# Per-head attention packed by halves of the array, and experts' weights split once with low halves streamed from DRAM

## The edit

1. Scores: a masked copy of the queries now serves two heads, one in the upper 64 rows and one in the lower 64. Each score matmul has 64 rows and 64 columns of weights, at one of four places of the array, in place of 128 rows and 64 columns. The mask of the queries has half the elements.
2. Mix: the values of each head lie in 32 columns, one half of them zero, so that an even and an odd head add up in the same 32 output rows; the output holds 128 rows without gaps for 8 heads. The output projection then has two blocks of weights in place of four, and the split of its input half the elements. The values' addition is made in two instructions.
3. Experts' weights: the first stage loads each slot's raw weights, rounds the high half into an SBUF tile that stays, subtracts the low half and stores it in DRAM. Later stages load a slot's low half into one of three buffers.
4. GpSimd subtracts the low half of the activations in every slot; before, VectorE did it in 12 of the 18.

```diff
-LOW_BY_POOL = 0, 1, 13, 14, 15, 16
+    lower = nc.dram_tensor("lower", [SLOTS, P, 3 * D], F32)
...
-        wo = pair("wo", [P, OC, D])
+        wo = pair("wo", [P, KD, D])
-        w_raw = sb("w_raw", [P, SLOTS, 3 * D])
-        w13 = [pair(f"w13_{i}", [P, 2 * D]) for i in range(2)]
-        w2 = [pair(f"w2_{i}", [P, D]) for i in range(3)]
+        w_hi = sb("w_hi", [P, SLOTS, 3 * D], F32R)
+        w_raw = [sb(f"w_raw{i}", [P, 3 * D]) for i in range(3)]
+        w_lo = [sb(f"w_lo{i}", [P, 3 * D], F32R) for i in range(3)]
-        qm = [sb(f"qm{i}", [P, HC, P]) for i in range(2)]
-        vw = sb("vw", [P, NWIN, D + HD])
+        qm = [sb(f"qm{i}", [P, HALF_C, P]) for i in range(2)]
+        vw = sb("vw", [P, NWIN, HEADS, PAIR])
-        oT = pair("oT", [P, OC, P])
+        oT = pair("oT", [P, KD, P])
...
 SyncE
+            def load_raw(e):
+                sp.dma_start(w_raw[e % 3][:, :], ins["moe"][:, e, :]).then_inc(raw_in[e % 3], 16)
+            def store_low(e):
+                sp.wait_ge(w_lo_ready, e + 1)
+                sp.dma_start(lower[e, :, :], w_lo[e % 3][:, :].bitcast(F32)).then_inc(lo_stored[e % 3], 16)
+            def load_low(v, e):
+                if not isinstance(v, int) or 18 * v + e >= 3:
+                    sp.wait_ge(y_ps, 36 * v + 2 * e - 4)
+                sp.dma_start(w_lo[e % 3][:, :].bitcast(F32), lower[e % SLOTS, :, :]).then_inc(lo_in[e % 3], 16)
...
+            for e in range(SLOTS):
+                store_low(e)
+                if e + 3 < SLOTS:
+                    load_raw(e + 3)
...
+            for i in range(3):
+                sp.wait_ge(lo_stored[i], 16 * (SLOTS // 3))
+            for e in range(3):
+                load_low(0, e)
+            with sp.Fori(0, BATCH - 2) as v:
+                for e in range(3, SLOTS + 3):
+                    load_low(v, e)
...
 GpSimd
-            def w_low(v, e):
...
+            def w_low(e):
+                pool.wait_ge(w_hi_ready, e + 1)
+                if e >= 3:
+                    pool.wait_ge(lo_stored[e % 3], 16 * (e // 3))
+                pool.tensor_tensor(w_lo[e % 3][:, :], w_raw[e % 3][:, :], w_hi[:, e, :].bitcast(F32),
+                                   ALU.subtract).then_inc(w_lo_ready, 1)
+            def act_low(v, e):
+                hi, lo = act[e % 2]
+                pool.wait_ge(act_hi, 18 * v + e + 1)
+                pool.tensor_tensor(lo[:, :], act_f[:, :], hi[:, :].bitcast(F32), ALU.subtract).then_inc(act_lo, 1)
             def slots(w, v, attn, moe, more):
                 for k in range(SLOTS):
-                    if moe and k + 1 < SLOTS:
-                        w_low(v, k + 1)
-                    if moe and k in LOW_BY_POOL:
-                        take_act_low(pool, v, k)
+                    if moe:
+                        act_low(v, k)
...
+                    if not moe:
+                        w_low(k)
...
 ScalarE
-            def w_high(v, e):
...
+            def w_high(e):
+                act_e.wait_ge(raw_in[e % 3], 16 * (e // 3 + 1))
+                act_e.activation(w_hi[:, e, :], w_raw[e % 3][:, :], ACT.Copy).then_inc(w_hi_ready, 1)
...
                     if moe:
-                        if k + 1 < SLOTS:
-                            w_high(v, k + 1)
                         tanh(v, k)
+                    else:
+                        w_high(k)
...
 VectorE
-                        if k not in LOW_BY_POOL:
-                            take_act_low(dve, v, k)
...
 TensorE
             def up(v, e, which):
...
+                        pe.wait_ge(w_hi_ready, SLOTS)
...
-                    pe.wait_ge(w13_lo, 18 * v + e + 1)
+                    pe.wait_ge(lo_in[e % 3], 16 * (6 * v + e // 3 + 1))
...
             def score(w, n):
...
-                for h in range(HC):
+                pe.sem_inc(unit_begun, 1)
+                for h in range(HALF_C):
                     for b in range(2):
                         first = window(2 * i + b)
-                        m = pe.matmul(ps_s[QB * b:QB * b + QB, h, :], qm[n % 2][:, h, QB * b:QB * b + QB],
-                                      kf[:, c, first:first + WIN], start=True, stop=True)
+                        for r in range(2):
+                            rows = slice(P // 2 * r, P // 2 * r + P // 2)
+                            m = pe.matmul(ps_s[QB * b:QB * b + QB, HALF_C * r + h, :],
+                                          qm[n % 2][rows, h, QB * b:QB * b + QB], kf[rows, c, first:first + WIN],
+                                          start=True, stop=True)
...
             def mix(w, n):
...
-                for h in range(HC):
-                    head = HC * c + h
-                    for b in range(2):
-                        m = pe.matmul(ps_o[32 * (h % HPC):32 * (h % HPC) + 32, h // HPC, QB * b:QB * b + QB],
...
+                for b in range(2):
+                    for odd in range(2):
+                        for h in range(HC // 2):
+                            m = pe.matmul(ps_o[PAIR * h:PAIR * h + PAIR, QB * b:QB * b + QB],
+                                          vw[:, 2 * i + b, HC * c + 2 * h + odd, :],
+                                          pT[:, 2 * h + odd, QB * b:QB * b + QB], start=odd == 0, stop=odd == 1,
+                                          skip_group_check=True)
...
             def project_out(w, i):
...
-                for c in range(OC):
+                for c in range(KD):
```

More of the change, by code:

```diff
@@ L812 @@
 OC = HEADS // HPC
+HALF_C = HC // 2
+PAIR = 2 * HD
 GATE_OPS = 25
 GATE_PARTS = 6, 15, 17, 19, GATE_OPS
-LOW_BY_POOL = 0, 1, 13, 14, 15, 16
 APART = 12
@@ L846, in experts @@
         band = sb("band", [P, 3, P])
-        hmask = sb("hmask", [P, HC])
+        hmask, hmask2 = sb("hmask", [P, HC]), sb("hmask2", [P, HALF_C])
         before4, before16 = sb("before4", [P, 4, 4]), sb("before16", [P, 16, 16])
@@ L895, in experts @@
         ps_v = [ps_p[:, 4 * j:4 * j + 4, :].rearrange("p (w a) t -> p w (a t)", w=2) for j in range(2)]
-        ps_o = ps_x[:, 0:2 * P].rearrange("p (c t) -> p c t", c=2)
+        ps_o = ps_x[:, 0:P]
         ps_yT = ps_x[:, :].rearrange("p (k t) -> p k t", k=KD)
@@ L902, in experts @@
         x_in, out_done = sem("x_in"), sem("out_done")
-        w_in = [sem(f"w_in{g}") for g in range(3)]
+        raw_in = [sem(f"raw_in{i}") for i in range(3)]
+        lo_stored, lo_in = [sem(f"lo_stored{i}") for i in range(3)], [sem(f"lo_in{i}") for i in range(3)]
         half_ready, zeros_ready, ones_ready = sem("half_ready"), sem("zeros_ready"), sem("ones_ready")
+        hmask2_ready, unit_begun = sem("hmask2_ready"), sem("unit_begun")
         attn_hi, attn_lo = sem("attn_hi"), sem("attn_lo")
@@ L923, in experts @@
         gate_ps, gate_exp, gate_step = sem("gate_ps"), sem("gate_exp"), sem("gate_step")
-        w13_hi, w13_lo, w2_hi, w2_lo = sem("w13_hi"), sem("w13_lo"), sem("w2_hi"), sem("w2_lo")
+        w_hi_ready, w_lo_ready = sem("w_hi_ready"), sem("w_lo_ready")
         g_ps, u_ps, tanh_ready = sem("g_ps"), sem("u_ps"), sem("tanh_ready")
         silu_ready, act_ready = sem("silu_ready"), sem("act_ready")
-        act_hi, act_lo, act_lo_pool = sem("act_hi"), sem("act_lo"), sem("act_lo_pool")
+        act_hi, act_lo = sem("act_hi"), sem("act_lo")
         y_ps, acc_ready = sem("y_ps"), sem("acc_ready")
@@ L943, in y_bank @@
             return ps_y[:, :, :]
[L945 to L954, removed]
         def schedule(eng, begin, slots, end):
@@ L982, in _ @@
             for dst, name in ((s[0][:, 0:4, :], "wq"), (s[0][:, 4:8, :], "wk"), (s[1][:, 0:4, :], "wv"),
-                              (pT[:, :, :], "wo"), (s[1][:, 4, 0:2 * EXPERTS], "wg")):
+                              (s[1][:, 4, 0:2 * EXPERTS], "wg")):
                 sp.dma_start(dst if name == "wg" else dst.rearrange("p a t -> p (a t)"), ins[name]).then_inc(attn_in,
                                                                                                              16)
+            for c in range(OC):
+                for h in range(HPC):
+                    row = HD * (HPC * (c % 2) + h)
+                    sp.dma_start(pT[row:row + HD, 2 * (c // 2):2 * (c // 2) + 2, :].rearrange("p a t -> p (a t)"),
+                                 ins["wo"][32 * h:32 * h + HD, D * c:D * c + D]).then_inc(attn_in, 16)
             for dst, name in ((band[:, :, :], "band"), (hmask[:, :], "hmask"),
@@ L990, in _, with store_out @@
                 sp.dma_start(dst, src).then_inc(consts_in, 16)
[L991 to L1000, removed]
+            def load_raw(e):
[7 more added lines that the diff above has]
+                sp.dma_start(w_lo[e % 3][:, :].bitcast(F32), lower[e % SLOTS, :, :]).then_inc(lo_in[e % 3], 16)
+            def store_out(v):
                 sp.wait_ge(acc_ready, 72 * v + 72)
@@ L1003, in _ @@
                              acc[:, :, :]).then_inc(out_done, 16)
-            for v in (BATCH - 2, BATCH - 1):
-                sp.wait_ge(acc_ready, 72 * v + 72)
```

(98 more changed lines are left out.)

## The program it belongs to

```python
def _L0_attn_ref(x, Wq, bq, Wk, bk, Wv, bv, Wo, bo):      # x: layernorm(h)
    q = (x @ Wq + bq).reshape(B, S, nh, hd)               # nh = hd = 16
    k = (x @ Wk + bk).reshape(B, S, nh, hd)
    v = (x @ Wv + bv).reshape(B, S, nh, hd)
    scores = jnp.einsum('bqhd,bkhd->bhqk', q, k) / jnp.sqrt(jnp.asarray(hd, x.dtype))
    band = jnp.abs(idx[:, None] - idx[None, :]) <= 32
    attn = jax.nn.softmax(jnp.where(band[None, None], scores, -jnp.inf), axis=-1)
    out = jnp.einsum('bhqk,bkhd->bqhd', attn, v).reshape(B, S, Hs)
    return out @ Wo + bo

def _L0_ffn_ref(hidden_states, ...):                      # hidden_states: layernorm(h)
    weights, idx = _gate(x, w_gate)                       # 4 of 16 experts, grouped top-k
    combine = (jax.nn.one_hot(idx, E) * weights[..., None]).sum(1)
    g = jax.nn.silu(jnp.einsum('th,efh->tef', x, w1_e))
    u = jnp.einsum('th,efh->tef', x, w3_e)
    routed = jnp.einsum('tef,ehf,te->th', g * u, w2_e, combine)
    return routed + _swiglu(x, w1_s, w3_s, w2_s)          # two shared experts
```

## Where the time went without the edit

| what | us |
|---|---|
| median of three runs | 2979.59 |
| lowest, highest | 2977.41, 2984.47 |
| the profiled execution's own time | 2983.24 |
| its span | 2981.4 |
| TensorE busy | 2795.7 (94%) |
| VectorE busy | 2387.8 (80%) |
| GpSimd busy | 1738.0 (58%) |
| ScalarE busy | 1545.1 (52%) |

### One profiled run, no edit

How to read it: one execution, slowest core, us unless ns; L and a number is a source line. 1 busy time by engine, 2 the same in 40 slices (tenths; PEclk the granted TensorE clock), 3 DMA queues, 4 the chain that set the end, 5 groups by cost and what they waited for, 6 DMA issues and landing times. The chain is left out here.

```text
span 2981.4 us, 61847 instructions
## 1 busy us (share of the span) xinstructions
PE 2795.7 (94%) x20960; PEld 2526.5 (85%) x20960; DVE 2387.8 (80%) x5458; ACT 1545.1 (52%) x3320; POOL 1738.0 (58%) x1463
## 2 busy tenths in 40 slices
PE   4999999999999999999999996699999999999999
PEld 3899899989998999899989985587878787878878
DVE  5877887788778777877787773598989898999988
ACT  2555555555555555554555543464637474655654
POOL 6555665565556555655565554374756565655654
PEclk7999999999999999999999997799999999999999
DMA  5100010001001000100000103000000000000000
GB/s 118 49 14 14 20 49 14 14 23 45 14 17 42 24 20 18 50 15 14 18 21 15 42 15 151 1 9 9 9 16 2 16 2 16 2 16 1 8 8 8
DMA packets 31557, 71.45 MB, mean 24 GB/s; under 512 B 4288, under 2 KB 19648, under 8 KB 30912
## 3 DMA queue, kind: packets, MB, share of 16 engines
q1 hardware_dynamic: 29760, 63.98, 6.0%
q0 software_dynamic: 1536, 4.20, 0.8%
HBM read 34.61 MB, written 8.39 MB: 14 GB/s over the span
## 5 line engine op out<-in xcount | busy, mean ns | idle before, releaser
L258 POOL TENSOR_TENSOR hid_lo<-hid,hid_hi 128x512 fp32r<-128x512 f32 x384 | 503.9, 1319 | 66.0 <-ACT hid_hi L349 62.0
L344 ACT ACTIVATE hid<-ps_hid,b 128x512 f32<-128x512 f32 x384 | 264.5, 689 | 442.2 <-PE ps_hid L36 408.7
L34 PE MATMUL ps_hid<-w_hi,hid_lo 128*128 128x256 f32 x1536 | 443.0, 288 | 3.0 <-POOL hid_lo L258 3.0
L36 PE MATMUL ps_hid<-w_hi,hid_hi 128*128 128x256 f32 x1536 | 435.3, 283 | 0.0
L35 PE MATMUL ps_hid<-w_lo,hid_hi 128*128 128x256 f32 x1536 | 435.2, 283 | 0.0
L280 POOL TENSOR_TENSOR rs<-ve,minus_half 128x1 f32<-128x1 f32 x192 | 131.5, 685 | 520.6 <-DVE ve L531 520.6
L34 PE MATMUL ps_hid<-h1T_hi,w_lo 128*128 128x512 f32 x768 | 309.3, 403 | 10.3 <-issue 8.5
L35 PE MATMUL ps_hid<-h1T_lo,w_hi 128*128 128x512 f32 x768 | 305.3, 397 | 0.0
L36 PE MATMUL ps_hid<-h1T_hi,w_hi 128*128 128x512 f32 x768 | 301.0, 392 | 0.0
L34 PEld LDWEIGHTS ps_hid<-w_hi,hid_lo 128*128 128x128 f32 x1536 | 295.7, 193 | 5.3 <-POOL hid_lo L258 3.4
L35 PEld LDWEIGHTS ps_hid<-w_lo,hid_hi 128*128 128x128 f32 x1536 | 295.3, 192 | 2.1
(11 more groups left out here) (220 smaller groups left out, 8733.2 us busy)
## 6 DMA issues: line engine op xcount, KB each, us to landing
hraw<-state SPq DMA_DIRECT2D x48, 512.0 KB, 2.9
w_raw<-in_w SPq DMA_DIRECT2D x12, 1024.0 KB, 10.6
e_w_raw<-in_moe SPq DMA_DIRECT2D x3, 2304.0 KB, 17.0
hidden<-state SPq DMA_DIRECT2D x8, 512.0 KB, 3.0
e_x<-hidden SPq DMA_DIRECT2D x8, 512.0 KB, 3.4
out<-e_acc SPq DMA_DIRECT2D x8, 512.0 KB, 3.3
g<-in_ln_g SPq DMA_DIRECT2D x12, 128.0 KB, 3.5
be<-in_ln_b SPq DMA_DIRECT2D x12, 128.0 KB, 4.6
```

Source lines behind the costliest of these rows:

```text
L34: pe.matmul(out, a[1], b[0], start=first, stop=False)
L36: return pe.matmul(out, a[0], b[0], start=False, stop=last)
L258: pool.tensor_tensor(hid_lo[:, f, :], hid[f % 2][:, :], hid_hi[:, f, :].bitcast(F32), ALU.subtract).then_inc(hid_lo_ready, 1)
L344: act.activation(hid[f % 2][:, :], ps_hid[f % 2][:, :], ACT.Relu, bias=b1[:, f:f + 1]).then_inc(hid_ready, 1)
```

## On the chip

Run time went down by 2.5%.

The median falls from 2979.8 to 2909.11 us (2897.27 to 2911.22 in four runs): a ratio of 0.9753, 95% interval 0.9724 to 0.9781, or 71 us less. The profiled execution is the shortest of the four, 2897.27 us with a span of 2895.5; the other three lie between 2908 and 2912. Its trace shows 86 us less span than the trace before, 15 us more than the medians show; why it is so much shorter than the other three is not known.

What follows compares the result with a forecast made beforehand. The prediction took TensorE as busy nearly all the time in the experts' stage, with VectorE and ScalarE close behind. 15 us per sequence times seven saved, 15 us added: 2980 - 105 + 15 = 2890 us, range 2850 to 2935.

Steps and rivals of the forecast that it cites:

- TensorE bounds the slots: Experts' stage: TensorE busy nearly all the time, VectorE and ScalarE close behind; fullest slots shrink by about 1 us.
- Scores 7.6 us less per sequence: Attention scores on TensorE: about 30 ns a record, from 59, so 0.95 us less per unit, 7.6 us per sequence.
- Projection 3.2 us less per sequence: Output projection on TensorE: six matmuls for twelve, 0.8 us less from 1.60, four times a sequence, 3.2 us.
- Relief of the other engines, about 4 us per sequence: Experts' slots: some TensorE waits for accumulation go too, making 15 us per sequence where TensorE's work gives 10.8.
- 15 us on the first stage: First attention: it now also splits 18 slots, stores them and loads them back, adding 15 us.
- Late weights as the way to a slower end: Streamed low halves arrive late: 1 us lost in each of 144 slots, row halves not overlapping, ending near 3050 us.

## Looking back

### Why the prediction held, and which of its terms did not

The forecast was 2890 us, with a range of 2850 to 2935; 2909 was measured. The main cause of the gain is that TensorE needs less time for the attention between the experts: with full-height scores (128 rows of weights) put back in the changed kernel, 46.2 of the 71 us were lost. In the profiled executions the seven stages that carry attention and experts shortened by 82.5 us, and TensorE's busy time in them by 77.9, some 8 of these by a higher granted clock.

**TensorE bounds the slots: right.** The fullest slots went from 7.77 to 6.86 us, and those with a projection from 9.19 to 7.57. With the new attention but the old handling of weights, the fullest took 6.86 too, and of two with a projection one took 7.57 and one 8.23; with the new weights but the old attention, the fullest took 7.77. The medians go down step by step: 2979.9 before, 2972.3 with the new weights and activation halves, 2955.3 with mix and projection packed as well, 2909.1 with the half-height scores.

**Scores 7.6 us less per sequence: right in kind, a little too large.** The forecast said 30 ns from one score record of TensorE to the next, as both halves of the rows would overlap. It is 32 ns, 0.87 us less per unit, 7.0 per sequence, and 46.2 / 7 = 6.6 in the time. That it is all overlap was wrong: with the same small matmuls, but the upper halves first and then the lower, the group took 1.52 us, against 1.90 at full height and 1.03 in alternation. Somewhat less than half of the saving (0.38 of 0.87) came without the alternation, the rest from it. The Trainium skill, "TensorEngine Tiling (Array Packing)", section Overview, gives up to 2x for a dimension of at most 64; here 1.90 / 1.03 = 1.8 agrees. The Trainium skill, "TensorE: Matmul & The Clock Gate", section Part 3: Packing small matmuls — row/col tiling, says that a weight load overlaps with running matmuls only where the row group differs. That fits the gain from alternation, but it does not hold throughout: full-height records, which all take the same rows, start 59 ns apart although the load of each is recorded at 137 ns. The measurement decides.

**Projection 3.2 us less per sequence: nearly right.** From start to start it went from 1.60 to 0.89 us, four times 0.71 or 2.8 us; packed mix and projection together brought 17.0 us in the time, 2.4 per sequence. In all, TensorE's two terms came to 9.0 us per sequence in the medians, of 10.8 forecast.

**Relief of the other engines, about 4 us per sequence: the term that failed.** The forecast gave 15 us per sequence where TensorE's own work made 10.8; the rest was to be TensorE's waits for the accumulation on VectorE, which no longer subtracts the activations' low halves. TensorE's waits in the seven stages, before (us in total, times, longest):

```profile
PE e_ps_y L34 <- DVE e_acc L1334: 12.4, 16, 1.3
PE e_ps_s L34 <- DVE e_acc L1334: 5.5, 6, 1.1
PE e_ps_y L34 <- DVE e_act_lo L953: 3.4, 6, 0.6
```

And after:

```profile
PE e_ps_y L34 <- DVE e_acc L1368: 9.9, 20, 0.6
PE e_ps_s L34 <- DVE e_acc L1368: 2.8, 6, 1.0
PE e_ps_y L34 <- POOL e_act_lo L1094: 7.1, 6, 1.2
```

The waits for accumulation were 17.9 us in all, so they could not give 4 us a sequence. They fell to 12.7, by 0.7 us a sequence, and the waits for the activations' low halves rose from 3.4 to 7.1, now that GpSimd makes them all. All idle time of TensorE fell from 48.9 to 44.3 us, 0.7 us a sequence, with a first wait of 4.1 us for streamed weights in it. Putting the activations' low halves back on VectorE changed the median by 0.2 us (2909.3 against 2909.1), though in its profiled execution TensorE idled 51.8 us. Splitting the weights once and moving the activation halves were worth 7.6 us alone and 16.5 us on top of the new attention: there is some relief, but most of it makes good what the new attention loses without it, when TensorE idles 65.4 us in these stages. In the medians, mix and projection, scores and weights brought 17.0 + 46.2 + 7.6 us, the 71 of the result, with the cost of the first stage already taken off; the forecast had 105 less 15, or 90.

**15 us on the first stage: also too large, the other way.** From the first statistics of x in `experts` to the first product of the experts (e_act_f) it took 115.0 us before and 118.4 after; with the new weights alone 119.2, with the new attention alone 112.9. (That first operation of VectorE came at 1821.6 us before; `experts` began at 1818, not at about 1790.) So splitting and storing 18 slots cost 4.2 us, most of it one wait of TensorE for the first low half, and the shorter attention gave part of it back. This miss and the one above have opposite signs, so it is partly luck that the sum came within 19 us.

**Late weights as the way to a slower end, with 1 us lost in each of 144 slots: did not happen.** A low half lands 3.0 us (median) after its request and TensorE waited for one only once, 4.1 us before the first slot. The 3050 us named for this end do not follow from the forecast's own terms: 2890 + 144 + 7 times 7.6 for scores without overlap is 3087.

The 16.5 us that the new attention alone lacks are in the main waits of TensorE for VectorE: with the weights split in every stage it waited 22.8 us for the accumulation and 14.3 us for the residual (e_h), against 12.7 and 4.7 with the full change. VectorE's operations ran longer there, as the last section shows. With these subtractions back on VectorE but the weights split once, the two waits were 17.4 and 9.3 us, about half way. What stays open is what each part of the splitting, on GpSimd and on ScalarE, adds, since they were not tried apart, and why the profiled execution of the changed kernel is 12 us shorter than its median.

### What to carry to other kernels

Where one engine fills its slots without a gap, price a change by that engine's start-to-start times alone, and count relief of the others only up to the waits for them that the trace shows: here VectorE lost 12 subtractions in a stage and the median did not notice. Small matmuls gained here when neighbours lay in different halves of the array's rows as well as of its columns, and the order of the loop was worth as much as the smaller size: 23.7 and 22.5 us. Weights that are used in every stage can stream from DRAM, if the request goes out early enough: here a low half landed in 3.0 us, and but for the very first every request went out 4.0 us or more ahead of the first use.

### What the runs showed of the hardware

VectorE's operations ran longer when GpSimd worked beside them. The normalisation of y on VectorE, 128x256, in groups by line from 2150 to 2790 us, first with the new attention alone (GpSimd splits weights in every stage, 377 us busy in 640), then with weights split once and the activation halves of 12 slots on VectorE as before (GpSimd 194 us):

```profile
L1314 DVE TENSOR_SCALAR e_y<-e_h,e_mvy,e_rsy 128x256 f32<-128x256 f32 x20 | 17.9, 894 | 0.0
```

```profile
L1341 DVE TENSOR_SCALAR e_y<-e_h,e_mvy,e_rsy 128x256 f32<-128x256 f32 x21 | 9.3, 445 | 0.0
```

The same operation takes 894 ns in one and 445 in the other; only the weights' handling differs. Single instructions show it too. In the kernel before, VectorE subtracted 96 low halves of activations in the stages with experts: 29 of them met no instruction of GpSimd and took 688 ns on average, the 67 others 1491, and up to 2220. With the weights split once and these subtractions on VectorE again, 82 of 96 met none and took 690 ns, the 14 others 1157. So VectorE's busy time before was in part lengthening beside GpSimd, and not work. The Trainium skill, "SBUF — State Buffer", section Who interferes with whom, names a pair of ports that VectorE and GpSimd share and that one of them holds for a whole instruction; these rows agree, though they do not show the port itself. In a full stage this did not decide the fullest slots, since TensorE did.
